# Local attention: scores by row halves, values with v held, inverted sums by way of DRAM

## Chip, cores and metric

One core of a Trainium2 chip. The metric is the device time of one execution of the whole program in microseconds; runs are compared by their median. The profile is that of one further execution.

## What is computed

The network is a chain of four blocks on 4096 tokens of 256 values. The change touches the last one, which runs twice (two layers of weights). Each layer is local attention with 8 heads of 64 and windows of 128 tokens, followed by a gated feed-forward network. Cut to the attention (all in f32):

```python
qkv = h @ wqkv                                   # h: x, half of its columns shifted by one token
q = l2norm(q) * qs;  k = l2norm(k) * ksc         # per head of 64
q, k = rotary_xpos(q, k)                         # rotation with a scale that depends on the position
sim = einsum('bhwid,bhwjd->bhwij', q * 8, look_around(k))   # a window of 128 queries sees its own and the window before
sim = where(mask, -finfo.max, sim)               # i < j or i > j + 128
out = einsum('bhwij,bhwjd->bhwid', softmax(sim), look_around(v))
x = x + out @ wo
```

## The kernel before

`window_attention` (line 106) is called once for each layer, on 32 tiles of 128 tokens; a tile is one window. Every engine has its own program, and the programs meet by semaphores alone: a `Count` is a semaphore that goes up by a fixed amount a tile, and `wait(engine, count, t, k)` waits until it has reached the k-th step of tile t. `tile_pairs` (line 72) runs a body for two tiles, then a loop over pairs, then the last two. The order of the work is therefore written out by hand, once for each engine, and each engine runs its list strictly in order.

TensorE, per tile t (lines 550 to 578): scores of pairs 0 and 1 (a pair is two heads; `scores`, line 504), transposes of the old tile's scaled values (`turn_o`, 488), scores of pair 2, transposes of the next tile's x (`turn_x`, 446), the old tile's output projection (`project_out`, 495), transposes of the probabilities of pair 0 (`pT_pair`, 513), scores of pair 3, the next tile's q and k projections (`project_qk`, 452), then transposes and values (`values`, 529) pair by pair, with the next tile's v projection, its q transposes and its k transposes between them.

A score matmul has all 128 rows: q of two heads lies on 128 partitions, and `kT` (line 137) holds k of the two heads with zeros in the other head's half, so that one matmul of 512 columns gives both heads. A value matmul holds the turned probabilities (128 x 128) and moves 64 columns of v; the result has queries on the partitions.

VectorE, per tile (lines 409 to 435): four mask pairs (`mask_pair`, line 379: add the mask, take the row maximum, make the bias; a mask pair waits for its scores and, since `masked` has two buffers, for the exps of two pairs before), the old tile's residual between them, then for the next tile rotation of q (`rotate`, 330: a cosine product, two half-width sine products and a sum), norms (353), rotation of k, normalising k and the gain of q (362), then the reciprocal of the tile's sums (426), the copy of turned k (372, two copies of 64 partitions) and the scaling of the tile's values by the inverted sums (432), one number for each query and head.

ScalarE (lines 298 to 317): exps with the sum of each row, the squares for the norms, and the copies out of PSUM (x, q, probabilities, turned values, v). GpSimd: the rotary table times the layer's scales (231) and the two powers of -0.5 for the norms (238). SP issues the loads of x, the tables and the residual, two tiles ahead, and the stores (lines 204 to 210).

## Time and profile before

| | |
|---|---|
| runs, median (lowest to highest) | 3371.63 us (3371.07 to 3374.14) |
| the profiled execution: its time / its span | 3372.15 us / 3370.4 us |
| busy of the span: TensorE, VectorE, ScalarE, GpSimd | 2949.9 (88%), 1791.6 (53%), 1154.0 (34%), 649.2 (19%) us |
| local attention, layer 0 / layer 1, from the span's start | about 1564 to 2168 us / 2460 to 3068 us |

A matmul row of a timeline merges neighbours: `x4` is four passes, each f32 matmul being two. The time behind the start is that from the first start to the last end; matmuls are pipelined and the last end is modelled, so lengths are best read from one start to the next. The brackets give idle time of the engine ahead of the row, and what ended it.

### The profile page before, as it was taken

Reading aid. Unit: us, or ns where it says so; the run is one execution under the profiler, and the core shown is the slowest. Engines: PE = TensorE matmul, PEld = TensorE weight load, DVE = VectorE, ACT = ScalarE, POOL = GpSimd, SP = SyncE. Lnnn points to the kernel's source line nnn. Section 1 sums busy time; section 2 is a strip of 40 time slices with the busy share of each in tenths; the row PEclk is TensorE's granted clock in tenths of the full one; section 3 lists DMA queues with packets and bytes.
Section 4 is the critical chain, followed back from the end, with each engine's and each line's share of the span. In section 5 each row is a group of like instructions: output and inputs, shape, how many; then the busy total and the mean of one; then the engine's idle time right before and its main releaser. Section 6 shows DMA issues by size and latency. Waiting matters only on the chain. (4 is left out here: it accounts for less than half of the span.)

```text
span 3370.4 us, 60468 instructions
## 1 busy us (share of the span) xinstructions
PE 2949.9 (88%) x19752; PEld 2122.9 (63%) x19753; DVE 1791.6 (53%) x4705; ACT 1154.0 (34%) x2610; POOL 649.2 (19%) x674
## 2 busy tenths in 40 slices
PE   4877785999999188997999999799979999997998
PEld 1456685999999166664666666545446666664554
DVE  4764445111111599996777777432247777673343
ACT  1640030222222233332555555311135555553111
POOL 0000020222222033332122221101012122121121
PEclk9989875999999599997999999899989999998999
DMA  2037651555555611112101111111021101101111
GB/s 57 29 98 208 186 172 54 185 181 178 185 178 166 201 29 33 33 33 63 35 28 35 30 33 35 60 32 37 31 65 31 35 28 35 35 28 40 60 50 35
DMA packets 194722, 258.32 MB, mean 77 GB/s; under 512 B 17050, under 2 KB 169395, under 8 KB 194486
## 3 DMA queue, kind: packets, MB, share of 16 engines
q1 hardware_dynamic: 170796, 219.08, 20.6%
q10 hardware_dynamic: 16906, 18.88, 1.9%
q0 software_dynamic: 6912, 18.88, 1.8%
q8 instruction: 72, 1.18, 0.1%
q14 instruction: 36, 0.29, 0.0%
HBM read 216.51 MB, written 40.28 MB: 76 GB/s over the span
## 5 line engine op out<-in xcount | busy, mean ns | idle before, releaser
L238 POOL TENSOR_TENSOR win_inv_norm<-win_norm,win_minus_half 128x8 f32<-128x8 f32 x128 | 215.3, 1700 | 888.1 <-DVE win_norm L360 888.1
L280 ACT ACTIVATE win_probs<-win_masked,win_bias,win_q_gain 128x256 f32<-128x256 f32 x512 | 303.8, 598 | 8.5 <-issue 8.5
L509 PE MATMUL win_ps_s<-win_kT,win_qT 128*128 128x512 f32 x512 | 262.1, 615 | 26.3 <-DVE win_kT L377 21.0
L2325 PEld LDWEIGHTS expert_ps_h<-expert_xT,first_high 128*128 128x128 f32 x2304 | 270.5, 193 | 5.5 <-issue 1.9
L2325 PE MATMUL expert_ps_h<-expert_xT,first_high 128*128 128x128 f32 x2304 | 271.1, 277 | 1.3 <-DVE expert_xT L2289 0.7
L2344 PE MATMUL expert_ps_y<-first_low,expert_hT 128*128 x1152 | 260.4, 379 | 0.0
L538 PE MATMUL win_ps_o<-win_v,win_pT 128*128 128x64 f32 x2048 | 249.9, 270 | 0.0
L538 PEld LDWEIGHTS win_ps_o<-win_v,win_pT 128*128 128x128 f32 x2048 | 243.9, 192 | 0.0
L458 PE MATMUL win_ps_qk<-last_w_qkv,win_hT 128*128 128x512 f32 x512 | 235.6, 604 | 1.4 <-issue 1.4
L387 DVE CUSTOM_DVE_ANT_0 win_masked<-win_ps_s,win_mask 128x256 f32<-128x256 f32 x512 | 196.4, 421 | 63.1 <-issue 62.6
L2344 PEld LDWEIGHTS expert_ps_y<-first_low,expert_hT 128*128 128x128 f32 x1152 | 213.6, 190 | 25.8
L765 ACT ACTIVATE ffn_act_g<-ffn_ps_g,ffn_bias_up 128x512 f32<-128x512 f32 x96 | 65.9, 686 | 425.6 <-PE ffn_ps_a L883 425.6
L893 PE MATMUL ffn_ps_y<-last_w_down,ffn_hidden 128*128 128x256 f32 (+1 forms) x768 | 190.5, 394 | 0.0
L883 PE MATMUL ffn_ps_g<-ffn_hT,last_w_up 128*128 128x512 f32 (+1 forms) x384 | 186.2, 608 | 3.6 <-issue 3.6
L2277 ACT ACTIVATE expert_hT<-expert_ps_h 128x512 f32<-128x512 f32 x144 | 86.0, 597 | 283.2 <-PE expert_ps_h L2325 283.2
L883 PE MATMUL ffn_ps_a<-ffn_hT,last_w_up 128*128 128x512 f32 (+1 forms) x384 | 181.0, 593 | 0.0
L458 PEld LDWEIGHTS win_ps_qk<-last_w_qkv,win_hT 128*128 128x128 f32 x512 | 99.1, 194 | 126.7 <-issue 126.7
L831 DVE SCALAR_TENSOR_TENSOR ffn_hidden<-ffn_ps_a,ffn_bias_up,ffn_act_g 128x512 f32<-128x512 f32 x96 | 72.0, 750 | 199.2 <-ACT ffn_act_g L765 199.2
L893 PEld LDWEIGHTS ffn_ps_y<-last_w_down,ffn_hidden 128*128 128x128 f32 (+1 forms) x768 | 135.2, 189 | 52.0 <-issue 38.8
L2289 DVE COPY expert_xT<-expert_ps_x 128x256 f32<-128x256 f32 x72 | 30.6, 425 | 255.1 <-PE expert_ps_x L2314 255.1
L525 PE MATMUL win_ps_T<-win_ident,win_probs 128*128 128x128 f32 x1024 | 154.2, 273 | 2.1 <-ACT win_pT L290 1.3
L338 DVE TENSOR_TENSOR win_by_cos<-win_ps_qk,win_rot_s 128x512 f32<-128x512 f32 x128 | 88.6, 692 | 125.0 <-ACT win_squares L255 96.1
(261 smaller groups left out, 5301.1 us busy)
## 6 DMA issues: line engine op xcount, KB each, us to landing
first_high<-expert_up SPq DMA_DIRECT2D x72, 1024.0 KB, 5.1
first_low<-taps_by_start SPq DMA_DIRECT2D x32, 576.0 KB, 4.9
first_low<-taps_by_start ACTq DMA_DIRECT2D x32, 576.0 KB, 5.2
first_low<-expert_down SPq DMA_DIRECT2D x8, 1024.0 KB
first_low<-out_rows SPq DMA_DIRECT2D x16, 512.0 KB, 8.7
win_rot<-rotary SPq DMA_DIRECT2D x64, 128.0 KB, 2.2
inner<-win_y SPq DMA_DIRECT2D x64, 128.0 KB, 1.7
ffn_x<-inner SPq DMA_DIRECT2D x16, 512.0 KB, 4.3
```

The costliest lines, as they stand in the source:

```text
L238: pool.tensor_tensor(inv_norm[:, a, :], norm2[:, a, :], minus_half[:, :], ALU.pow)\
L280: act.activation(probs[:, p % 2, j, :], masked[:, p % 2, j, :], ACT.Exp, bias=bias[:, p, j:j + 1], scale=q_gain[u][:, h:h + 1], accum_out= ...
L338: dve.tensor_tensor(by_cos[:, a, :, :], q4, tab[:, a, 0:1, :].to_broadcast([P, HEADS, HEAD_DIM]), ALU.mult)\
L387: dve.tensor_tensor_reduce(out=masked[:, p % 2, j, :], in0=ps_s[:, p % 2, j, :], in1=mask[:, which, :, :].rearrange("p a k -> p (a k)"), s ...
L458: mm = pe.matmul(ps_qk[:, a, :], hT[:, k, :], w_qkv[:, k, a * INNER:(a + 1) * INNER], start=(k == 0), stop=(k == KT - 1))
L509: pe.matmul(ps_s[:, p % 2, :, :].rearrange("q j k -> q (j k)"), qT[:, p, :], kT[:, p, :, :, :].rearrange("d j a k -> d (j a k)"), start=Tr ...
L525: mm = pe.transpose(ps_T[:, int(p == 1), n, :], probs[:, p % 2, n // 2, (n % 2) * P:(n % 2 + 1) * P], ident[:, :])
L538: mm = pe.matmul(ps_o[:, cols], pT[:, p % 2, 2 * j + a, :], v[:, a, cols], start=(a == 0), stop=(a == 1))
L883: mm = pe.matmul(bank[0:n, f % 2, :], w_up[:, k, a * HIDDEN + f * P:a * HIDDEN + f * P + n], hT[:, k, :], start=(k == 0), stop=(k == KT - 1))
L893: mm = pe.matmul(ps_y[:, b, (n % 2) * DIM:(n % 2 + 1) * DIM], hidden[0:rows(f), f, n * P:(n + 1) * P], w_down[0:rows(f), f, :], start=(f = ...
L2325: mm = pe.matmul(ps_h[:, u, n, f * P:(f + 1) * P], w_up[u][:, k, cols], xT[u][:, k, :], start=(k == 0), stop=(k == KT - 1))
L2344: mm = pe.matmul(ps_y[:, u, 0:DIM], hT[u][:, f, :], w_down[:, bass.ds((expert * FT + f) * DIM, DIM)], start=(f == 0), stop=(f == FT - 1))
```

## The change

Scores are done by eight matmuls a tile, each of 64 rows (one head of a pair) and 256 columns, in two groups of two pairs; the zeros in `kT` go, and the two heads of a pair write different PSUM banks. The values hold v (64 columns) and move the turned probabilities, so that the result has the head's 64 dimensions on half of the partitions and needs no transpose before the output projection; all 16 value matmuls of a tile stand together. Since the queries now lie along the columns, the inverted sums are turned by TensorE to 8 rows of 128, copied to SBUF, stored to DRAM and read back by two DMAs that repeat each head's row on 64 partitions. The scaling moves to the next tile, behind its masks. The transposes of the values and their copy on ScalarE go. Besides: x is turned two tiles ahead (two buffers of `hT`), q and k projections are split around the second score group, the two half-width sine products become one, the two copies of k one, and the factor 8 of q goes into the squares and the norm floor instead of an instruction of its own. The diff, cut to what the prediction speaks of:

```diff
-        kT = s.sbuf("kT", [P, PAIRS, 2, 2, P])
+        kT = s.sbuf("kT", [P, PAIRS, 2, P])
-        pT = s.sbuf("pT", [P, 2, 4, P])
-        o = s.sbuf("o", [P, INNER])
-        oT = s.sbuf("oT", [P, INNER // P, P])
+        inv_turned = [s.sbuf(f"inv_turned{u}", [HEADS, P]) for u in (0, 1)]
+        inv_wide = [s.sbuf(f"inv_wide{u}", [P, PAIRS, P]) for u in (0, 1)]
+        pT = s.sbuf("pT", [P, PAIRS, 4, P])
+        oT = s.sbuf("oT", [P, PAIRS, P])
...
+                def spread(t, u, pair):
+
+                    wait(sp, inv_sb, t)
+                    wait(sp, oT_done, t - 2)
+                    sp.dma_start(inv_rows[u], inv_turned[u][:, :]).then_inc(inv_stored[u], DMA)
+                    sp.wait_ge(inv_stored[u], (pair + 1) * DMA)
+                    for j in (0, 1):
+                        rows = inv_rows[u].rearrange("(o p j) q -> j o p q", o=1, j=2)[j]
+                        sp.dma_start(inv_wide[u][j * HEAD_DIM:(j + 1) * HEAD_DIM, :, :],
+                                     rows.to_broadcast([HEAD_DIM, PAIRS, P])).then_inc(inv_spread[u], DMA)
+
+                def step(t, u):
+                    reload(t, u)
+                    store(t - 1, 1 - u)
+                    load_res(t + 1, 1 - u)
+
+                spread(0, 0, 0)
+                with sp.Fori(0, TILES // 2 - 2) as i:
+                    step(i * 2 + 1, 1)
+                    spread(i * 2 + 1, 1, i)
+                    step(i * 2 + 2, 0)
+                    spread(i * 2 + 2, 0, i + 1)
...
                 def tile(t, u, i, more):
-                    if not first(t):
-                        turned_o(t - 1)
-                    wait(act, inv_done, t - 1)
                     exps(t, u, 0)
-                    if more:
-                        turned_h(t + 1)
                     exps(t, u, 1)
+                    if more:
+                        square(t + 1, 0)
                     pT_copy(t, 0)
                     exps(t, u, 2)
                     if more:
-                        square(t + 1)
+                        square(t + 1, 1)
                     pT_copy(t, 1)
                     exps(t, u, 3)
                     pT_copy(t, 2)
                     if more:
                         turned_q(t + 1)
                     pT_copy(t, 3)
+                    if more and not before_last(t):
+                        turned_h(t + 2, u)
                     if more:
                         keep_v(t + 1, 1 - u)
...
-                    for n, (to, of) in enumerate(((0, H2), (H2, 0))):
-                        dve.tensor_tensor(by_sin[:, a, :, to:to + H2], q4[:, :, of:of + H2],
-                                          tab[:, a, 1:2, to:to + H2].to_broadcast([P, HEADS, H2]), ALU.mult)\
-                            .then_inc(sin_done.sem, 1)
+                    dve.tensor_tensor(by_sin[:, a, :, :].rearrange("p h (b d) -> p h b d", b=2),
+                                      ps_qk[:, a, :].rearrange("p (h b d) -> p h b d", h=HEADS, b=2)[:, :, ::-1, :],
+                                      tab[:, a, 1:2, :].rearrange("p o (b d) -> p o b d", b=2).to_broadcast(halves), ALU.mult)\
+                        .then_inc(sin_done.sem, 1)
...
-                    dve.tensor_scalar(q_gain[u][:, :], inv_norm[:, 0, :], 8.0, None, ALU.mult).then_inc(gain.sem, 1)
...
-                    for j in (0, 1):
-                        half = slice(j * HEAD_DIM, (j + 1) * HEAD_DIM)
-                        dve.tensor_copy(kT[half, :, j, u, :], ps_T[half, 1, :, :]).then_inc(kT_sb.sem, 1)
+                    dve.tensor_copy(kT[:, :, u, :], ps_T[:, 0, :, :]).then_inc(kT_sb.sem, 1)
...
+                def turned_inv(t, u):
+                    wait(dve, inv_ps, t)
+                    wait(dve, oT_done, t - 2)
+                    dve.tensor_copy(inv_turned[u][:, :], ps_T[0:HEADS, 1, 0, :]).then_inc(inv_sb.sem, 1)
+
+                def scale_o(t, u, pair):
+                    dve.wait_ge(inv_spread[u], (pair + 1) * 2 * DMA)
+                    wait(dve, pv_done, t)
+                    wait(dve, y_ps, t - 1)
+                    dve.tensor_tensor(oT[:, :, :], ps_o[:, :, :], inv_wide[u][:, :, :], ALU.mult).then_inc(oT_done.sem, 1)
...
+                    mask_pair(t, u, 0, which)
+                    mask_pair(t, u, 1, which)
+                    mask_pair(t, u, 2, which)
+                    mask_pair(t, u, 3, which)
+                    if not first(t):
+                        scale_o(t - 1, 1 - u, i + u - 1)
+                    if more:
+                        rotate(t + 1, 1 - u, 0)
+                    if more:
+                        norms(t + 1)
                     if not first(t):
                         add_residual(t - 1, 1 - u, i + u - 1)
                     if more:
                         rotate(t + 1, 1 - u, 1)
+                    invert_total(t, u)
                     if more:
                         normalise_k(t + 1, 1 - u)
+                    turned_inv(t, u)
                     if more:
                         turned_k(t + 1, 1 - u)
...
+                def scores(t, b):
+
+                    if b == 0:
+                        wait(pe, s_masked, t - 1)
                     else:
+                        wait(pe, s_masked, t, 4)
+                    for p in (2 * b, 2 * b + 1):
+                        for j in (0, 1):
+                            half = slice(j * HEAD_DIM, (j + 1) * HEAD_DIM)
+                            mm = pe.matmul(ps_s[:, j, p % 2, :], qT[half, p, :],
+                                           kT[half, p, :, :].rearrange("d a k -> d (a k)"), start=True, stop=True)
+                    mm.then_inc(s_ps.sem, 1)
...
+                def values(t):
+
+                    wait(pe, v_sb, t)
+                    wait(pe, oT_done, t - 1)
+                    for p in range(PAIRS):
+                        wait(pe, pT_sb, t, p + 1)
                         for a in (0, 1):
+                            for j in (0, 1):
+                                h = 2 * p + j
+                                mm = pe.matmul(ps_o[j * HEAD_DIM:(j + 1) * HEAD_DIM, p, :], v[:, a, h * HEAD_DIM:(h + 1) * HEAD_DIM],
+                                               pT[:, p, 2 * j + a, :], start=(a == 0), stop=(a == 1))
                     mm.then_inc(pv_done.sem, 1)
+
+                def turn_inv(t, u):
+
+                    wait(pe, inv_done, t)
+                    wait(pe, pT_sb, t, 2)
+                    if not last(t):
+                        wait(pe, qT_sb, t + 1)
+                    pe.transpose(ps_T[0:HEADS, 1, 0, :], inv_total[u][:, :], ident[:, :]).then_inc(inv_ps.sem, 1)
...
                 def tile(t, u, i, more):
                     wait(pe, qT_sb, t)
                     wait(pe, kT_sb, t)
                     scores(t, 0)
+                    if more:
+                        project(t + 1, 1 - u, 0)
                     scores(t, 1)
+                    if more:
+                        project(t + 1, 1 - u, 1)
+                    pT_pair(t, 0, more)
+                    pT_pair(t, 1, more)
                     if not first(t):
                         project_out(t - 1)
                     pT_pair(t, 2, more)
                     if more:
+                        project_v(t + 1, 1 - u)
                         turn_q(t + 1)
                     pT_pair(t, 3, more)
+                    turn_inv(t, u)
                     if more:
                         turn_k(t + 1)
+                    values(t)
+                    if more and not before_last(t):
+                        turn_x(t + 2, u, i + 1)
```

## Rows read from the trace of the kernel before

**Rows 1.** Windows: start:end, length, busy time (instructions) of PE, PEld, DVE, ACT, POOL, PEclk.

```profile
1564.00:2168.00 604.00, 567.12 (x2880) 384.45 (x2880) 415.25 (x1312) 317.76 (x832) 132.52 (x100) 0.99 0.12 36
2460.00:3068.00 608.00, 569.23 (x2880) 385.44 (x2880) 415.14 (x1312) 318.99 (x833) 132.54 (x99) 0.98 0.12 36
```

**Rows 2.** Timeline of TensorE in one steady tile of layer 0: start, length, instructions.

```profile
1802.78 1.98 PE L509 MATMUL win_ps_s<-win_kT,win_qT 128*128 128x512 f32 x4 [0.39 <-DVE win_kT L377]
...
1808.30 1.02 PE L509 MATMUL win_ps_s<-win_kT,win_qT 128*128 128x512 f32 x2
1809.16 3.60 PE L458 MATMUL win_ps_qk<-last_w_qkv,win_hT 128*128 128x512 f32 x8
...
1818.29 0.63 PE L484 MATMUL win_ps_T<-win_ident,win_k_turned 128*128 128x128 f32 x4 [0.33 <-ACT win_qT L260]
1818.76 1.90 PE L538 MATMUL win_ps_o<-win_v,win_pT 128*128 128x64 f32 x16
1820.97 0.70 PE L509 MATMUL win_ps_s<-win_kT,win_qT 128*128 128x512 f32 x1 [0.31 <-DVE win_kT L377]
```

**Rows 3.** Timeline of VectorE in the same tile.

```profile
1804.08 0.06 DVE L385 MEMSET win_spare<- 128x2 f32 x1 [0.73 <-PE win_ps_s L509]
...
1805.25 0.06 DVE L385 MEMSET win_spare<- 128x2 f32 x1
...
1805.98 0.08 DVE L387 DVE_READ_ACCUMULATOR2_ANT win_top<- 128x1 f32 x1
...
1812.50 0.75 DVE L341 TENSOR_TENSOR win_by_sin<-win_ps_qk,win_rot_s 128x256 f32<-128x256 f32 x2
1813.28 0.69 DVE L350 TENSOR_TENSOR win_turned<-win_by_cos,win_by_sin 128x512 f32<-128x512 f32 x1
1813.89 1.21 DVE L356 TENSOR_REDUCE win_norm<-win_squares 128x16 f32<-128x1024 f32 x1
...
1815.24 0.69 DVE L338 TENSOR_TENSOR win_by_cos<-win_ps_qk,win_rot_s 128x512 f32<-128x512 f32 x1
...
1817.41 0.69 DVE L366 TENSOR_TENSOR win_k_turned<-win_turned,win_inv_norm 128x512 f32<-128x512 f32 x1
...
1819.44 0.19 DVE L426 RECIPROCAL win_inv_total<-win_total 128x8 f32<-128x8 f32 x1
...
1822.14 0.42 DVE L387 CUSTOM_DVE_ANT_0 win_masked<-win_ps_s,win_mask 128x256 f32<-128x256 f32 x1 [0.50 <-issue]
```

**Rows 4.** Timeline of TensorE in the chunk attention: scores by column halves.

```profile
1355.40 1.94 PE L1310 MATMUL chunk_ps_s<-chunk_kx,chunk_qT 128*64 128x512 f32 x8
1357.16 0.35 PE L1321 MATMUL chunk_ps_c<-chunk_k_mean,chunk_qT 128*64 128x8 f32 x8
```

**Rows 5.** Timeline of TensorE in the gated feed-forward network.

```profile
2307.23 1.88 PE L883 MATMUL ffn_ps_a<-ffn_hT,last_w_up 128*42 128x512 f32 x4
2309.16 1.09 PE L867 MATMUL ffn_ps_T<-ffn_ident,ffn_normed 128*128 128x128 f32 x8
2310.09 11.90 PE L893 MATMUL ffn_ps_y<-last_w_down,ffn_hidden 128*128 128x256 f32 x48
2321.92 1.55 PE L883 MATMUL ffn_ps_g<-ffn_hT,last_w_up 128*128 128x512 f32 x3
```

**Rows 6.** The page's costliest groups: busy us, mean ns, idle before and its releaser.

```profile
L280 ACT ACTIVATE win_probs<-win_masked,win_bias,win_q_gain 128x256 f32<-128x256 f32 x512 | 303.8, 598 | 8.5 <-issue 8.5
```

**Rows 7.** The page's DMA issues: count, KB of one, median us from issue to landing.

```profile
win_rot<-rotary SPq DMA_DIRECT2D x64, 128.0 KB, 2.2
inner<-win_y SPq DMA_DIRECT2D x64, 128.0 KB, 1.7
```

**Rows 8.** Timeline of the last tile of layer 0.

```profile
2148.30 1.95 PE L509 MATMUL win_ps_s<-win_kT,win_qT 128*128 128x512 f32 x4
...
2154.03 11.23 SPq L202 DMA_DIRECT2D inner<-win_y  x2
```

**Rows 9.** Windows: the long convolution, columns as in rows 1.

```profile
233.00:409.00 176.00, 130.89 (x4595) 123.63 (x4599) 86.99 (x79) 0.00 (x0) 0.00 (x0) 0.91 0.70 208
```

More of the change, by code:

```diff
@@ L185, in load_res, with store, reload @@
                     sp.dma_start(x_res[u][:, :], x_in[bass.ds(t * P + 1, P), :]).then_inc(res_loaded[u], DMA)
+                def store(t, u):
+                    wait(sp, y_done, t)
+                    sp.dma_start(x_out[bass.ds(t * P + 1, P), :], y[u][:, :]).then_inc(y_stored[u], DMA)
+                def reload(t, u):
+                    wait(sp, hT_ps, t)
+                    wait(sp, rot_ready, t)
+                    load(t + 2, u)
                 for u in (0, 1):
@@ L260, in turned_q @@
                     act.copy(qT[:, :, :], ps_T[:, 1, :, :]).then_inc(qT_sb.sem, 1)
-                def turned_o(t):
-                    wait(act, oT_ps, t)
-                    wait(act, y_ps, t - 1)
-                    act.copy(oT[:, :, :], ps_T[:, 0, :, :]).then_inc(oT_sb.sem, 1)
                 def keep_v(t, u):
@@ L470, in turn_q @@
                     wait(pe, turned_done, t, 1)
-                    if not first(t):
+                    if first(t):
+                        wait(pe, hT_sb, t)
+                    else:
                         wait(pe, pT_sb, t - 1, 2)
-                    else:
-                        wait(pe, hT_sb, t)
                     for n in range(PAIRS):
@@ L515, in pT_pair @@
                     if p == 0:
-                        wait(pe, oT_sb, t - 1)
+                        wait(pe, kT_sb, t)
                     elif p == 1:
-                        if more:
-                            wait(pe, hT_sb, t + 1)
-                        else:
-                            wait(pe, kT_sb, t)
+                        wait(pe, hT_sb, t + 1 if more else t)
+                        wait(pe, inv_sb, t - 1)
                     else:
@@ L540, in values, with project_out @@
                     mm.then_inc(pv_done.sem, 1)
-                pe.wait_ge(consts_set, 3)
+                def turn_inv(t, u):
[4 more added lines that the diff above has]
+                    pe.transpose(ps_T[0:HEADS, 1, 0, :], inv_total[u][:, :], ident[:, :]).then_inc(inv_ps.sem, 1)
+                def project_out(t):
+                    wait(pe, oT_done, t)
+                    if not last(t):
+                        wait(pe, v_sb, t + 1)
+                    for n in range(PAIRS):
+                        mm = pe.matmul(ps_v[:, 0:DIM], oT[:, n, :], w_o[:, n, :], start=(n == 0), stop=(n == PAIRS - 1))
+                    mm.then_inc(y_ps.sem, 1)
```

236 lines of the change are left out of this document (93 added, 143 removed).

## The prediction

> **What bounds the kernel now.** I first set the stretches of the two calls of the changed function side by side [rows 1]: TensorE is busy 567 of 604 us and 569 of 608 us, VectorE 415, ScalarE 318, GpSimd 133, at a granted clock of 0.99 and 0.98 (the 2.4 GHz level). Over 32 tiles that is 17.7 us of TensorE a tile, 13.0 of VectorE, 9.9 of ScalarE. Then the timeline of TensorE in one steady tile [rows 2]: from the first scores of one tile to those of the next it is 1820.97 - 1802.78 = 18.19 us, and only two gaps carry a wait (0.33 and 0.31 us). So TensorE's own work is the bound, about 17.5 us. Then VectorE in the same tile [rows 3]: it runs the tile's masks, then the next tile's rotations, norms and k, and its waits end on others. That order stays after the change, and I lay it out below, because once TensorE's work shrinks it is what is left.
>
> **TensorE after the change.** Each f32 matmul is two passes in the trace. One score matmul of 512 columns takes 1809.16 - 1808.30 = 0.86 us, so a pass of 512 columns is 0.43, of 256 columns 0.215, of 128 columns 0.107 [rows 2].
>
> Scores: four matmuls of 128 rows become eight of 64 rows by 256 columns, 16 passes of 0.215. No row shows two row halves together. Bounds: one after another 16 x 0.215 = 3.44 us a tile, what they cost now; in pairs 1.72. The nearest row is the chunk attention's, where two column halves (128 rows by 64 columns of the array) take eight passes of 512 columns in 1357.16 - 1355.40 = 1.76 us [rows 4], four times 0.43 and not eight: halves of the array run at once, in f32 too. I take pairs, 1.72; the two halves write different PSUM banks. By the Trainium skill (TensorE: Matmul & The Clock Gate, "Measured speedup vs the span model") four row tiles gained 3.07 of 4 times, which no run here shows; by that share, an estimate from the page, each group of 0.86 would be 1.12 and the total 32 us above my sum.
>
> Values: 16 matmuls with pT held and 64 columns of v moving take 32 passes a tile of (1.90 - 0.27) / 15 = 0.109 us, 0.27 being one pass's own length [rows 2]: 3.5 us. With v held and pT moving they are 32 passes of 128 columns in column halves: in pairs 16 x 0.107 = 1.72, one after another 3.43. Rows 4 show pairs for this very shape of array [rows 4]; 1.72.
>
> Turns and switches: four transposes of o go (0.44 us, about as those of k, 0.47 [rows 2]); one of the inverted sums comes (0.11). From column halves to the full array the gated FFN takes 2309.16 - 2307.23 = 1.93 us for four passes of 0.43, 0.21 too much; its 48 passes of 256 columns, with four short spells of 42 rows between, take 2321.92 - 2310.09 = 11.83 instead of 10.3, 0.37 for each way in and out [rows 5]. A tile gets two spells of row halves, one of column halves and one narrow transpose: about 1.4 us. Sum: 17.5 - 1.7 - 1.8 - 0.4 + 0.1 + 1.4 = 15.1 us a tile.
>
> **The chain that is left.** By the waits of the diff one tile takes the following, counted from its first scores [rows 2, 3]. (1) Scores of pairs 0 and 1 to the first mask: 1822.14 - 1820.97 = 1.17. (2) Masks 0 and 1, whose four heads the second score group now waits for: 1804.08 to 1805.98 + 0.08 is 1.98, with the handover 2.03; TensorE fills most of it with the q projection. (3) Second score group to mask 2: 1.17. Masks 2 and 3: 2.15 (one pair starts 1.17 after the one before). The exps of pair 0 (two of 0.60 [rows 6]) are done before mask 2 may start and cost nothing; if scores came sooner they would be late next. (4) The scaling of the old tile's values: 512 elements, 0.61 (start to start, 1813.28 to 1813.89). (5) Rotation of q: 0.61 + 0.69 + 0.61 = 1.91; the two half-width sine products (0.78) become one of 512 elements, about 0.69 with its wait. Halves read in reversed order have no row; I take the same time per element, and a doubled one would add 1.2 a tile. (6) Norms, 1813.89 to 1815.24: 1.35 (a floor by a tensor instead of a scalar, on 16 elements, changes nothing I can price). Residual 0.39, half of the 0.78. Rotation of k 1.91. Reciprocal 0.15. Normalising k and handing it over: 1818.29 - 1817.41 = 0.88. (7) TensorE: turn k 0.47, values 1.72 with 0.15 for the way in (0 to 0.21), turn x 0.22 with 0.21 for the way out, 0.18 into row halves (half of 0.37).
>
> Sum 1.17 + 2.03 + 1.17 + 2.15 + 0.61 + 1.91 + 1.35 + 0.39 + 1.91 + 0.15 + 0.88 + 0.47 + 1.87 + 0.43 + 0.18 = 16.67, against 15.1 of TensorE alone and less than 13.0 of VectorE: no engine but this chain across the two sets the pace. It may be off by half a microsecond either way; I take 16.6.
>
> **What lies beside it.** VectorE's copy of k (now one of 128 partitions, two of 64 before) and the small copy of the turned sums run under the values. The gain of q goes with its instruction and its wait for GpSimd. ScalarE loses one copy; its second square is ready some 0.1 us ahead of the norms, so it is the first to be late if ScalarE slips. TensorE comes to the transpose of the sums about 0.3 us before it must turn k; that wait on the reciprocal stands ahead of k and the values, and is next to show. GpSimd's powers start after the norm floor and end before the first bias wants them; its queue has nothing moved past it.
>
> **The detour of the inverted sums.** SP gets three more DMAs a tile: a store of 4 KB and, once it has landed, two reads of 128 KB. A store lands 1.7 us and a load of 128 KB 2.2 us after its issue [rows 7]; with three issues and the handovers I estimate 5.5 us. The sums are turned near 13.7 of this chain; the scaling wants them at 6.5 of the next tile, 16.6 + 6.5 - 13.7 = 9.4 us later. So it is hidden, with 4 us to spare. SP waits for its store ahead of the loads of tile t+3, which TensorE wants over 10 us later. In the last tile nothing hides it: from its first scores to the end of the last store's issue it is 2154.03 + 11.23 - 2148.30 = 17.0 us now [rows 8], and I expect about 3.5 more in each layer. The start of a layer loses about half a microsecond of k copies.
>
> **Sum.** 31 periods a layer, two layers: 62 x (18.19 - 16.6) = 98.6 us less, 7 more at the ends, 1 less at the starts: 3372.15 - 98.6 + 7 - 1 = 3279.5, against the profiled execution's own time, 0.5 us above the median of the runs. I say 3279.
>
> **Rivals.** Row halves one after another. Place: the two score groups, both on the chain. Price: 0.86 each, period 18.3, 62 x 0.1 + 6 = 13 us slower: 3385. It turns the sign once the two groups together cost 1.5 us more than in pairs. For it: no row shows row halves at once, and the FFN's 42-row spells have no partner. Against: column halves do it [rows 4]. 0.10.
>
> Weights not hidden. If loads of v (64 columns, 0.054 us at the rate of rows 2) stood between the passes of a half, a pair would cost 0.16, the values 2.56, the total 53 us more: 3332. For it: 32 loads come with short passes. Against: the values now pair a load of 128 columns with 0.054 us of moving in 0.109 [rows 2], no more than twice the moving, and rows 4 leave no gap between pairs. 0.07. By that mechanism the Trainium skill (TensorE: Matmul & The Clock Gate, Part 3, "The mechanism") lets a weight load overlap a running matmul only in another row group; rows 4 disagree, as their column halves share one.
>
> The detour comes late. Beyond 9.4 us it sets the period, beyond 11 the kernel is slower; at 12 us the period is 19.1 and the time 3434. For it: the store must land in DRAM before it is read, in 512 pieces of 512 B. Against: 1.7 and 2.2 us in rows 7. 0.04.
>
> TensorE is the bound after all, the chain being shorter than laid out: 15.1 us a tile, 3372 - 192 + 6 = 3186. For it: I let no two steps of VectorE overlap more than the trace shows. Against: each wait stands in the diff. 0.06.
>
> The clock: the long convolution, TensorE busy 131 of 176 us, kept 0.91 [rows 9]; at that, the 4.7 us of TensorE in the chain would take 0.5 more, 29 us in all, which is inside the range.
>
> **How the numbers follow.** The forecast has 0.70; its own range is 3235 to 3325 (half a microsecond a tile either way, and the clock upwards). Small things that cancel it to no change have 0.03. A measurement here can tell about 0.2%, 7 us, from no change. Faster: forecast, weights and TensorE bound, 0.83; same 0.03; slower: row halves and detour, 0.14. The range, 3225 to 3345, takes in the weights and leaves out TensorE as the bound, row halves one after another and the late detour, 0.20 together.
>
> **What would show it.** The tile's period near 16.6 in TensorE's timeline; the score matmuls in two groups, each followed by something else 0.9 to 1.1 us later (1.7 or more: the first rival); the values in 1.8 to 2.1 (2.6: the second); VectorE's scaling with no idle time before it that ends on a DMA (else the third); TensorE waiting before the second score group on masks, and before k on VectorE. TensorE never idle, or a granted clock below 0.9 in these stretches, would make the argument wrong.

## The result and the profile after

| | before | after |
|---|---|---|
| median of the runs compared | 3371.35 us (4 runs, 3365.56 to 3374.14) | 3319.16 us (4 runs, 3317.42 to 3323.40) |
| ratio, 95% interval | | 0.9849 [0.9832, 0.9866] |
| profiled execution: time / span | 3372.15 / 3370.4 us | 3320.08 / 3318.3 us |

The kernel is 52 us faster; 92 were forecast. Nearly all of the miss lies in one place, the period of the tile (the time from one tile's first scores to the next tile's). The windows of the two layers after the change, with the columns of [rows 1]:

```profile
1564.00:2140.00 576.00, 495.43 (x3033) 310.75 (x3034) 375.64 (x1215) 295.51 (x800) 140.11 (x101) 0.98 0.18 52
2430.00:3020.00 590.00, 501.41 (x3059) 314.32 (x3057) 376.87 (x1217) 296.89 (x801) 140.20 (x102) 0.98 0.17 52
```

TensorE is busy 495.43 us in 32 tiles of layer 0, 15.5 a tile (15.1 were added up), at a clock of 0.98. From the first issue of a layer to its last store it is 577 us each time; before it was 600 and 605. The layers lose 51 us together, so nearly all the gain is there.

The timeline of TensorE in one steady tile, which answers to [rows 2]:

```profile
1811.67 1.13 PE L533 MATMUL win_ps_s<-win_kT,win_qT 64*128 64x256 f32 x8
1812.73 1.98 PE L494 MATMUL win_ps_qk<-last_w_qkv,win_hT 128*128 128x512 f32 x4
1814.65 1.13 PE L533 MATMUL win_ps_s<-win_kT,win_qT 64*128 64x256 f32 x8
...
1822.36 1.98 PE L501 MATMUL win_ps_v<-last_w_qkv,win_hT 128*128 128x512 f32 x4 [1.35 <-DVE win_y L440]
1824.18 0.60 PE L512 MATMUL win_ps_T<-win_ident,win_turned 128*128 128x128 f32 x4
1824.61 0.60 PE L547 MATMUL win_ps_T<-win_ident,win_probs 128*128 128x128 f32 x4
1825.54 0.27 PE L570 MATMUL win_ps_T<-win_ident,win_inv_total 128*8 128x128 f32 x1 [0.33 <-ACT win_qT L294]
1825.94 0.66 PE L520 MATMUL win_ps_T<-win_ident,win_k_turned 128*128 128x128 f32 x4
1826.53 1.97 PE L560 MATMUL win_ps_o<-win_pT,win_v 128*64 128x128 f32 x32
1828.42 0.33 PE L486 MATMUL win_ps_T<-win_ident,win_x 128*128 128x128 f32 x1
...
1828.79 1.13 PE L533 MATMUL win_ps_s<-win_kT,win_qT 64*128 64x256 f32 x8
```

Scores stand in two groups of eight passes, each followed 1.06 us later by a projection: pairs, with the switch. The 32 passes of the values take 1828.42 - 1826.53 = 1.89 us. And one row was not laid out: the v projection (L501) of the next tile waits 1.35 us for VectorE's residual (L440). The waits of layer 0 by line and releaser, with total, count and longest, have it in each steady tile:

```profile
PE win_ps_v L501 <- DVE win_y L440: 40.7, 30, 1.4
```

This tile is 17.12 us long, the next one 17.5; the two kinds alternate. In the longer kind the second score group waits 0.25 us for the masks; why only there was not tried. Between the value groups of the 2nd and the 31st tile it is (2120.70 - 1618.73) / 29 = 17.31 us a tile in layer 0 and 17.31 in layer 1. Before it was 18.22 and 18.27 by the same reading, and 16.6 was forecast.

VectorE in the same tile, which answers to [rows 3]:

```profile
1812.86 0.42 DVE L411 CUSTOM_DVE_ANT_0 win_masked<-win_ps_s,win_mask 128x256 f32<-128x256 f32 x1 [2.66 <-issue]
...
1815.84 0.42 DVE L411 CUSTOM_DVE_ANT_0 win_masked<-win_ps_s,win_mask 128x256 f32<-128x256 f32 x1 [1.05 <-ACT win_probs L309]
...
1817.83 0.69 DVE L434 TENSOR_TENSOR win_oT<-win_ps_o,win_inv_wide 128x512 f32<-128x512 f32 x1
1818.44 0.68 DVE L364 TENSOR_TENSOR win_by_cos<-win_ps_qk,win_rot_s 128x512 f32<-128x512 f32 x1
1819.04 0.68 DVE L367 TENSOR_TENSOR win_by_sin<-win_ps_qk,win_rot_s 128x512 f32<-128x512 f32 x1
...
1820.45 1.22 DVE L384 TENSOR_REDUCE win_norm<-win_squares 128x16 f32<-128x1024 f32 x1
...
1821.88 0.42 DVE L440 TENSOR_TENSOR win_y<-win_ps_v,win_x_res 128x256 f32<-128x256 f32 x1
1822.22 0.68 DVE L364 TENSOR_TENSOR win_by_cos<-win_ps_qk,win_rot_s 128x512 f32<-128x512 f32 x1
...
1824.20 0.20 DVE L423 RECIPROCAL win_inv_total<-win_total 128x8 f32<-128x8 f32 x1
1824.37 0.69 DVE L394 TENSOR_TENSOR win_k_turned<-win_turned,win_inv_norm 128x512 f32<-128x512 f32 x1
```

The scaling (L434) has no idle time ahead of it, so the detour by DRAM is hidden. The normalised k starts at 1824.37 and ends 0.69 later; with the handover TensorE could turn it at about 1825.25. It does so at 1825.94. In the longer tile that follows it is 1843.45 - 1841.80 = 1.65 us from one to the other.

The page's DMA issue of the new reads, with the columns of [rows 7], and then rows of the timeline of the last tile of layer 0, which answers to [rows 8]:

```profile
win_inv_wide<-inv_rows SPq DMA_DIRECT2D x128, 128.0 KB, 3.1
```

```profile
2122.60 1.13 PE L533 MATMUL win_ps_s<-win_kT,win_qT 64*128 64x256 f32 x8
...
2139.08 0.69 DVE L434 TENSOR_TENSOR win_oT<-win_ps_o,win_inv_wide 128x512 f32<-128x512 f32 x1 [5.00 <-DMA win_inv_wide<-inv_rows]
...
2139.83 3.64 PE L577 MATMUL win_ps_v<-last_w_o,win_oT 128*128 128x256 f32 x8 [4.17 <-DVE win_oT L434]
...
2143.96 0.35 SPq L193 DMA_DIRECT2D inner<-win_y  x1
```

The reads of the spread sums land 3.1 us after their issue, not 2.2. In the last tile nothing hides the detour: the scaling waits 5.00 us, and the output projection behind it, for which TensorE had stood idle 4.17 us, takes 3.64 us instead of the 1.99 of a steady tile. The granted clock from 2139 to 2144 us was 0.66. The tile is 2143.96 + 0.35 - 2122.60 = 21.7 us long, 4.7 more than before. In layer 1 the last tile takes 3016.27 + 0.36 - 2995.99 = 20.6 us, where it took 3066.14 + 0.35 - 3048.10 = 18.4 before: 2.2 more.

### The profile page after: what moved, and what is told of

It is laid out like the page before. It is cut to its first block and busy times, and to the rows that moved or that the text cites. A ratio compares the mean times of both kernels' runs of the same rounds, so it can differ in the third digit from the quotient of the medians.

```text
span 3318.3 us, 60912 instructions
## 1 busy us (share of the span) xinstructions
PE 2808.3 (85%) x20072; PEld 1975.9 (60%) x20073; DVE 1713.3 (52%) x4513; ACT 1110.2 (33%) x2546; POOL 664.9 (20%) x678
## 5 line engine op out<-in xcount | busy, mean ns | idle before, releaser
L271 POOL TENSOR_TENSOR win_inv_norm<-win_norm,win_minus_half 128x8 f32<-128x8 f32 x128 | 232.0, 1831 | 811.1 <-ACT win_probs L309 803.3
L309 ACT ACTIVATE win_probs<-win_masked,win_bias,win_inv_norm 128x256 f32<-128x256 f32 x512 | 302.4, 593 | 90.7 <-DVE win_bias L417 90.7
L494 PE MATMUL win_ps_qk<-last_w_qkv,win_hT 128*128 128x512 f32 x512 | 260.0, 632 | 1.1 <-issue 1.1
L501 PE MATMUL win_ps_v<-last_w_qkv,win_hT 128*128 128x512 f32 x256 | 126.5, 617 | 81.4 <-DVE win_y L440 81.4
L316 ACT COPY win_pT<-win_ps_T 128x512 f32<-128x512 f32 x256 | 148.9, 582 | 91.5 <-PE win_ps_T L547 91.4
L533 PE MATMUL win_ps_s<-win_kT,win_qT 64*128 64x256 f32 x1024 | 147.5, 407 | 11.5 <-DVE win_top L411 10.6
L494 PEld LDWEIGHTS win_ps_qk<-last_w_qkv,win_hT 128*128 128x128 f32 x512 | 89.4, 194 | 109.2 <-issue 109.2
L547 PEld LDWEIGHTS win_ps_T<-win_ident,win_probs 128*128 128x128 f32 x1024 | 122.0, 141 | 45.6 <-issue 35.0
L547 PE MATMUL win_ps_T<-win_ident,win_probs 128*128 128x128 f32 x1024 | 144.6, 274 | 4.4 <-ACT win_probs L309 2.8
```

Of the source, the lines that this page charges most:

```text
L271: pool.tensor_tensor(inv_norm[u][:, a, :], norm2[:, a, :], minus_half[:, :], ALU.pow)\
L309: act.activation(probs[:, p % 2, j, :], masked[:, p % 2, j, :], ACT.Exp, bias=bias[:, p, j:j + 1], scale=inv_norm[u][:, 0, h:h + 1], accum ...
L316: act.copy(pT[:, p, :, :], ps_T[:, int(p == 1), :, :]).then_inc(pT_sb.sem, 1)
L494: mm = pe.matmul(ps_qk[:, a, :], hT[u][:, k, :], w_qkv[:, k, a * INNER:(a + 1) * INNER], start=(k == 0), stop=(k == KT - 1))
L501: mm = pe.matmul(ps_v[:, :], hT[u][:, k, :], w_qkv[:, k, 2 * INNER:3 * INNER], start=(k == 0), stop=(k == KT - 1))
L533: mm = pe.matmul(ps_s[:, j, p % 2, :], qT[half, p, :], kT[half, p, :, :].rearrange("d a k -> d (a k)"), start=True, stop=True)
```

## The experiments

**The wait that was not laid out.** Two runs take it away in different ways. The first puts the q transposes ahead of the v projection on TensorE:

```diff
                     if more:
-                        project_v(t + 1, 1 - u)
                         turn_q(t + 1)
+                        project_v(t + 1, 1 - u)
```

> TensorE turns q before it projects v, so that the turn falls into the idle time ahead of the v projection; nothing else moves. Theory (the residual, on which the v projection waits, puts v, the turns and the narrow transpose on the chain ahead of k): k is turned about 0.5 us sooner in each tile, period 17.3 to about 16.8, total 3320 - 62 x 0.5 = about 3288. Rival 1 (VectorE's own steps are longer than laid out and set the period): no change, 3319. Rival 2 (the detour of the inverted sums sets it): no change.

Measured: 3288.17 us (3282.71 to 3292.59), 0.9759 [0.9740, 0.9778] of before. TensorE's timeline:

```profile
1825.35 0.66 PE L512 MATMUL win_ps_T<-win_ident,win_turned 128*128 128x128 f32 x4
1826.76 1.98 PE L501 MATMUL win_ps_v<-last_w_qkv,win_hT 128*128 128x512 f32 x4 [0.75 <-DVE win_y L440]
...
1829.86 0.66 PE L520 MATMUL win_ps_T<-win_ident,win_k_turned 128*128 128x128 f32 x4 [0.57 <-ACT win_pT L316]
```

The q transposes run in the old gap. The mean period is 16.79, so 62 x 0.52 = 32 us less; 31 were measured. k is now turned behind a copy of the last pair's probabilities.

The second moves VectorE's residual ahead of the norms, so that the v projection is released sooner:

```diff
-                    if more:
-                        norms(t + 1)
                     if not first(t):
                         add_residual(t - 1, 1 - u, i + u - 1)
+                    if more:
+                        norms(t + 1)
```

> VectorE adds the residual before the norms instead of after them. Theory (the wait on the residual): v is projected about 1 us sooner, while VectorE stalls some 0.3 us for the output projection and hands on k that much later; k is turned about 0.4 us sooner than now, total about 3295. Rival 1 (VectorE's own steps set the period): the stall of 0.3 us adds, 3319 + 62 x 0.3 = about 3338. Rival 2 (the detour): no change.

Measured: 3285.58 us (3280.66 to 3287.41), 0.9751 [0.9735, 0.9768]:

```profile
1826.07 1.99 PE L501 MATMUL win_ps_v<-last_w_qkv,win_hT 128*128 128x512 f32 x4 [0.24 <-DVE win_y L440]
...
1829.52 0.27 PE L570 MATMUL win_ps_T<-win_ident,win_inv_total 128*8 128x128 f32 x1 [0.60 <-DVE win_inv_total L423]
1830.26 0.65 PE L520 MATMUL win_ps_T<-win_ident,win_k_turned 128*128 128x128 f32 x4 [0.47 <-DVE win_k_turned L394]
```

The wait for the residual falls from 1.35 to 0.24 us, the mean period to 16.76, 62 x 0.55 = 34 us less; 33.6 were measured. TensorE now waits for k itself (L394), as the forecast had it. Both runs point to the same wait, and the rivals that leave the time unchanged or raise it fall.

The third lets the v projection come last, so that the copy of the last pair's probabilities is made under it:

```diff
                     if more:
-                        project_v(t + 1, 1 - u)
                         turn_q(t + 1)
                     pT_pair(t, 3, more)
+                    if more:
+                        project_v(t + 1, 1 - u)
                     turn_inv(t, u)
```

> The v projection of the next tile stands behind the q transposes and the last pair's probabilities, ahead of the inverted sums. Theory: TensorE's waiting room for the residual is then empty of work that the chain wants, and the tile is VectorE's chain again. With the q transposes alone moved, k was normalised at 1829.38 and TensorE turned it at 1829.86, behind a copy of the last pair's probabilities; here that copy is made under the v projection, so k is turned about 0.25 to 0.3 us sooner. Period 16.95 - 0.3 = 16.65, the chain as it was first added up (16.67), and about 62 x 0.3 = 18 us less than with the q transposes alone: 3270. Rival: the remaining difference of that chain lies in masks and exps and not in TensorE's order; then the period stays at 16.9 and the time at 3285 to 3290.

Measured: 3273.67 us (5 runs, 3272.48 to 3275.85), 0.9722 [0.9709, 0.9735]:

```profile
1829.52 0.66 PE L547 MATMUL win_ps_T<-win_ident,win_probs 128*128 128x128 f32 x4 [0.99 <-ACT win_pT L316]
...
1831.74 0.27 PE L570 MATMUL win_ps_T<-win_ident,win_inv_total 128*8 128x128 f32 x1
1832.13 0.65 PE L520 MATMUL win_ps_T<-win_ident,win_k_turned 128*128 128x128 f32 x4
```

In the expectations of this run and of the two under the faster version below, periods are those of the longer kind of tile; this one is 16.68. The mean is 16.52, 0.79 less than in the changed kernel: 62 x 0.79 = 49 us, and 45 were measured. TensorE's wait (0.99, for a copy by ScalarE) is now where it costs little, and k is turned 0.83 us after its normalisation began (1832.13 - 1831.30 in VectorE's timeline; 0.88 was forecast). With this order of TensorE alone, the chain takes about what the prediction had added up.

**Row halves.** Scores as before the change, on 128 rows with zeros, and with them the two copies of k of 64 partitions (left out of the cut below); all else as changed:

```diff
...
-                        for j in (0, 1):
-                            half = slice(j * HEAD_DIM, (j + 1) * HEAD_DIM)
-                            mm = pe.matmul(ps_s[:, j, p % 2, :], qT[half, p, :],
-                                           kT[half, p, :, :].rearrange("d a k -> d (a k)"), start=True, stop=True)
+                        mm = pe.matmul(ps_s[:, p % 2, :, :].rearrange("q j k -> q (j k)"), qT[:, p, :],
+                                       kT[:, p, :, :, :].rearrange("d j a k -> d (j a k)"), start=True, stop=True)
```

> Scores alone as before the change: k of the two heads with zeros in the other head's rows, matmuls of 128 rows and 512 columns, two for each group, and two copies of k of 64 partitions; all else as changed. Theory: both score groups lie on the chain in full and the row halves run in pairs. A group is then four passes of 0.43 = 1.72 us and needs no switch, where it takes 1.06 with its switch: 0.66 for each group, 1.32 a tile, period 18.6, 62 x 1.32 = 82 us more: 3401. If the second group hides half under the masks, 3360. Rival: row halves bring nothing on the chain (the scores wait for other engines anyway); then the time stays within 15 us of the changed kernel.

Measured: 3413.86 us (3407.55 to 3418.20), 1.0137 [1.0121, 1.0152] of before:

```profile
1825.99 1.88 PE L533 MATMUL win_ps_s<-win_kT,win_qT 128*128 128x512 f32 x4
1827.71 1.88 PE L496 MATMUL win_ps_qk<-last_w_qkv,win_hT 128*128 128x512 f32 x4
1829.82 1.98 PE L533 MATMUL win_ps_s<-win_kT,win_qT 128*128 128x512 f32 x4 [0.22 <-DVE win_top L413]
1831.64 1.88 PE L496 MATMUL win_ps_qk<-last_w_qkv,win_hT 128*128 128x512 f32 x4
```

A group takes 1.72 and 1.82 us. The mean period is 18.83, 62 x 1.52 = 94 us more, and 95 were measured. Row halves are worth that; the two groups alone are (1.72 - 1.06) + (1.82 - 1.06) = 1.42 us longer, nearly all of it. Without row halves the change would lose.

Whether the halves run at once was asked by their order. First, within a score group both lower halves, then both upper ones:

```diff
-                    for p in (2 * b, 2 * b + 1):
-                        for j in (0, 1):
+                    for j in (0, 1):
+                        for p in (2 * b, 2 * b + 1):
```

> The same eight score matmuls, but in each group the two of the lower rows first and then the two of the upper rows, and not in turns. Theory: halves run at once only where neighbours in the list lie on different halves. A group is then 0.43 alone, 0.43 in which the second of the lower and the first of the upper run together, and 0.43 alone, 1.29 us instead of 0.86: 0.43 for each group, 0.86 a tile, 53 us more: 3372. If nothing runs together, 1.72 a tile, 107 us more: 3426. Rival: the order does not matter, as the two halves have queues of their own; then the time stays within 10 us of the changed kernel.

Measured: 3322.06 us (3317.38 to 3323.67), 0.9862 [0.9847, 0.9877]: no difference, and my theory that only neighbours pair is wrong. That left open whether a pass of 64 rows is simply short. So a half was put alone on the array, one half of each group ahead of the projection and the other behind it:

```diff
...
-                    scores(t, 0)
+                    scores(t, 0, 0)
                     if more:
                         project(t + 1, 1 - u, 0)
-                    scores(t, 1)
+                    scores(t, 0, 1)
+                    scores(t, 1, 0)
                     if more:
                         project(t + 1, 1 - u, 1)
+                    scores(t, 1, 1)
```

> In each score group the two matmuls of the lower rows stand ahead of the q or k projection and the two of the upper rows behind it, so that a row half is alone on the array. Only the length of such a spell is wanted, from its first score to the projection's start; the time is longer, as the masks wait for the projection. Theory one: row halves gain by running at once. A half alone is then four passes of 0.215 = 0.86 us, with the switch 1.06, as long as both halves together now. Theory two: a pass of 64 rows takes half the time by itself and nothing runs at once, which would also explain that the order of the halves made no difference. A half alone is then 0.43, with the switch 0.63.

One profiled run, 3906.91 us; TensorE's timeline, the second group of one tile and the first group of the next:

```profile
1857.37 2.07 PE L532 MATMUL win_ps_s<-win_kT,win_qT 64*128 64x256 f32 x4 [2.15 <-DVE win_top L411]
1859.37 3.78 PE L494 MATMUL win_ps_qk<-last_w_qkv,win_hT 128*128 128x512 f32 x4
1863.08 1.41 PE L532 MATMUL win_ps_s<-win_kT,win_qT 64*128 64x256 f32 x4
...
1878.02 1.13 PE L532 MATMUL win_ps_s<-win_kT,win_qT 64*128 64x256 f32 x4
1879.08 1.98 PE L494 MATMUL win_ps_qk<-last_w_qkv,win_hT 128*128 128x512 f32 x4
```

A half alone takes 1879.08 - 1878.02 = 1.06 us to the projection's start, as long as both halves together. The starts of the single passes in the trace leave no other reading: a half's passes follow each other by 0.216 us both there and in the changed kernel, and in the changed kernel each has one of the other half beside it, 0.007 us later. So the halves run at once. The rest of the time is read below, under the clock.

**Values.** All lower halves of a tile first, then all upper ones:

```diff
-                    for p in range(PAIRS):
-                        wait(pe, pT_sb, t, p + 1)
-                        for a in (0, 1):
-                            for j in (0, 1):
+                    wait(pe, pT_sb, t)
+                    for j in (0, 1):
+                        for p in range(PAIRS):
+                            for a in (0, 1):
```

> The 16 value matmuls of a tile in another order: all eight of the lower half of the array's columns, then all eight of the upper half. Theory (halves run at once only where neighbours in the order use different halves): values 1.9 to about 3.6 us a tile, 62 x 1.7 = 105 us slower, about 3425. Rival (the halves overlap whatever the order, or the gain came from shorter weight loads alone): values stay below 2.2 us, within 20 us of 3319.

Measured: 3400.97 us (3399.51 to 3404.77), 1.0093 [1.0076, 1.0110] of before:

```profile
1823.55 3.33 PE L560 MATMUL win_ps_o<-win_pT,win_v 128*64 128x128 f32 x32
1826.81 0.33 PE L486 MATMUL win_ps_T<-win_ident,win_x 128*128 128x128 f32 x1
```

The values take 3.26 us instead of 1.89: 62 x 1.37 = 85 more, and 82 were measured. The same within a pair, four passes of one half and then four of the other:

```diff
                     for p in range(PAIRS):
                         wait(pe, pT_sb, t, p + 1)
-                        for a in (0, 1):
-                            for j in (0, 1):
+                        for j in (0, 1):
+                            for a in (0, 1):
```

> The same value matmuls pair by pair as in the changed kernel, but within a pair the two of the lower half first and then the two of the upper half: four passes of one half, four of the other. Theory one: a pass runs beside its neighbour only, so that each change of half brings together about the 1.6 passes that came together in the run with all lower halves first (3.43 - 3.26 = 0.17 us); seven changes give 7 x 0.17 = 1.2 off 3.43, values of 2.2 to 2.4 us and 20 to 30 us more than the changed kernel: 3340 to 3350. Theory two: some passes of one half can stand in line while the other half starts, as the scores with four and four passes suggest; then the values stay at 1.9 and the time within 5 us of the changed kernel.

Measured: 3322.31 us (3318.95 to 3324.50), 0.9854 [0.9839, 0.9869]:

```profile
1806.73 2.02 PE L560 MATMUL win_ps_o<-win_pT,win_v 128*64 128x128 f32 x32
1808.68 0.33 PE L486 MATMUL win_ps_T<-win_ident,win_x 128*128 128x128 f32 x1
```

1.95 us: nearly nothing lost. Column halves run at once too; with four passes of a half in a row they still do, with 16 hardly. The single passes of the run with 16 in a row show where it ends: they start 0.109 us apart, and only around the change of halves do eight start in 0.39 us (1824.91 to 1825.30). The other half's first pass starts there when three of the first half are still to start, and so it does with four in a row, in the values and in the scores of the run above. Lengths between 4 and 16 were not tried.

**The detour.** The small store made and waited for twice, and five times:

```diff
-                    sp.dma_start(inv_rows[u], inv_turned[u][:, :]).then_inc(inv_stored[u], DMA)
-                    sp.wait_ge(inv_stored[u], (pair + 1) * DMA)
+                    for n in (1, 2):
+                        sp.dma_start(inv_rows[u], inv_turned[u][:, :]).then_inc(inv_stored[u], DMA)
+                        sp.wait_ge(inv_stored[u], (pair * 2 + n) * DMA)
```

> SP stores the turned inverted sums twice, waiting for each, before it reads them back: one more landing, about 1.3 us by the trace after the change, in each tile. Theory (the detour has nearly 4 us to spare): no change in the steady tiles and one landing more at the end of each layer, 3319 to 3324. Rival 2 (the detour sets the period): 62 x 1.3 = 80 us slower, about 3400.

Measured: 3321.64 us (3319.02 to 3323.01), 0.9858 [0.9841, 0.9874]: hidden. With `range(1, 6)` and `pair * 5` in place of the 2:

> The small store of the turned inverted sums is made and waited for five times instead of once. In the changed kernel the store is issued at 1809.03, the reads at 1810.27 and 0.63 later, and a read lands 3.1 us after its issue: 1814.0; the scaling starts at 1817.83. So the way has 3.8 us to spare by this reading. With the store made twice, each further store took 1.23 us and the time did not move. Theory: four more stores take 4.9 us, 1.1 more than is to spare; VectorE's scaling then waits for the read in each tile, and the period grows by 1.1: 62 x 1.1 = 68 us, and 4.9 more in each last tile, 10 us: 3397. Rival: the reads land as early as I took before the run, 2.2 us, so that the spare time is 4.7 us; then about 0.2 a tile and the two last tiles, 3340. If the way never decides, only the last tiles show it: 3329.

Measured: 3392.02 us (3390.57 to 3396.36), 1.0075 [1.0059, 1.0092] of before. VectorE's timeline:

```profile
1826.87 0.69 DVE L435 TENSOR_TENSOR win_oT<-win_ps_o,win_inv_wide 128x512 f32<-128x512 f32 x1 [1.16 <-DMA win_inv_wide<-inv_rows]
```

The scaling waits for the reads in each tile, here 1.16 us (88.7 us in 64 tiles); 73 us more than the changed kernel, 78 expected. So the way has about 3.8 us to spare.

**A faster version.** On top of the run with the v projection last, whose edit is not shown again, two places were tried for the transposes of x, which stand between the values and the next scores. First, behind the v projection (the waits that guard the buffer which x shares with the inverted sums change with it and are left out):

```diff
...
                     if more:
                         project_v(t + 1, 1 - u)
+                    if more and not before_last(t):
+                        turn_x(t + 2, u, i + 1)
                     turn_inv(t, u)
...
                     values(t)
-                    if more and not before_last(t):
-                        turn_x(t + 2, u, i + 1)
```

> As the run with the v projection behind the probabilities, and x of two tiles on is turned behind the v projection, where TensorE waits for k, and no longer between the values and the next scores. Theory: what stands on TensorE between the values and the next tile's first scores is on the chain in full. From the first transpose of x to the first scores it is 1828.79 - 1828.42 = 0.37 us now; the direct step from column halves to row halves may keep up to 0.18 of it. Period 16.65 - 0.2 to 0.37 = 16.3 to 16.45, and 12 to 23 us less than the run without it: 3247 to 3258. Rival: the transposes only push the inverted sums and k back by as much, and the time stays within 4 us of that run.

Measured: 3287.45 us (5 runs, 3282.14 to 3289.13), 0.9757 [0.9743, 0.9770], 14 us more than without it:

```profile
1832.44 0.27 PE L486 MATMUL win_ps_T<-win_ident,win_x 128*128 128x128 f32 x1
...
1833.29 0.27 PE L572 MATMUL win_ps_T<-win_ident,win_inv_total 128*8 128x128 f32 x1 [0.46 <-ACT win_hT L282]
1833.40 0.63 PE L520 MATMUL win_ps_T<-win_ident,win_k_turned 128*128 128x128 f32 x4
```

The inverted sums must not be written over x before ScalarE has copied it, and wait 0.46 us for that; k stands behind them. From the end of the v projection to k it is 1833.40 - 1832.44 = 0.96 us instead of 1832.13 - 1831.74 = 0.39. The 0.38 saved at the other end does not pay for that: both theory and rival missed, as the loss is larger than the rival's. The mean period is 16.67, so 62 x 0.15 = 9 of the 14 us lie in the tiles; where the rest lies was not asked. Second, between k and the values:

```diff
                         turn_k(t + 1)
-                    values(t)
                     if more and not before_last(t):
                         turn_x(t + 2, u, i + 1)
+                    values(t)
```

> As the run with the v projection behind the probabilities, with x of two tiles on turned between k and the values. It waits there for VectorE's copy of the inverted sums, which is done before k is turned, and not for ScalarE. Theory: only the order of full array, column halves and row halves changes. The two transposes cost 0.22 us ahead of the values and nothing is left between the values and the scores but one direct step, which took 1819.00 - 1817.11 = 1.89 us with the values where the way by x took 1818.29 - 1816.02 = 2.27. Period 16.68 - (2.27 - 1.89) + 0.22 = 16.52, 62 x 0.16 = 10 us less than the run without it: 3264. Rival: the transposes wait for the copy of the inverted sums, or the switch is paid on the way in instead; then the time is that of the run without it within 4 us, or a few us longer.

Measured: 3264.72 us (5 runs, 3262.22 to 3267.59), 0.9683 [0.9670, 0.9697]:

```profile
1826.15 0.27 PE L486 MATMUL win_ps_T<-win_ident,win_x 128*128 128x128 f32 x1
...
1826.46 1.97 PE L560 MATMUL win_ps_o<-win_pT,win_v 128*64 128x128 f32 x32
1828.36 1.13 PE L533 MATMUL win_ps_s<-win_kT,win_qT 64*128 64x256 f32 x8
```

No wait is added, and the values go straight over into the scores. The mean period is 16.36. This is the fastest version here, 107 us below the kernel before by this ratio and 54 below the changed one.

## Why the prediction was right in direction and 40 us short

**What held.** The bound passes from TensorE to the chain across TensorE and VectorE. Scores in pairs (a group of 1.06 with its switch), values 1.89 (1.72 and 0.15 were taken), the scaling 0.61, the way to the masks 1.19 (1.17). The sine products read in reversed order take 0.68, as 512 elements in plain order do, so the doubled price does not arise. The detour takes 5.6 us from the turning of the sums (5.5): 0.62 to the store's issue (1825.54 to 1826.16), and 5.0 from there: a tile earlier SP issues the store at 1809.03 and the reads at 1810.27 and 0.63 later, and 3.1 after that it is 1814.0. It has 3.8 to spare (4), but that the sum came out is luck, as two of its parts were mis-sized and partly cancel: the store lets the reads go after 1.24 us (1.7 taken), and they land after 3.1 (2.2). The clock stayed at 0.98.

Of the signs that were named two did not appear as stated. In the steady tiles of layer 0 (1620 to 2110 us) TensorE never waits for VectorE's k, and ahead of the second score group it waits for masks in every other tile only (14 times, 3.5 us in all).

By the Trainium skill (TensorE: Matmul & The Clock Gate, "Measured speedup vs the span model") four row tiles gained 3.07 of 4 times. These runs, with two halves in f32, show no such loss: one half alone and both together take 1.06 us.

**What failed.** The step is the sentence that TensorE comes to the transpose of the sums 0.3 us before it must turn k. No row or sum was given for it: 15.1 us of TensorE's work stood against a chain of 16.67, and the list was not followed in order. Measured, the sums are turned at 1825.54, 0.29 us after the time at which k could be turned (1825.25). The v projection needs the residual to be done, because both use `ps_v`. The change puts the residual behind the norms, and behind the v projection stand the q transposes, the last pair's probabilities, the sums and k. In the tile shown:

| step of the chain | forecast | measured |
|---|---|---|
| first scores to first mask, masks 0 and 1 to the second group | 3.20 | 1.19 + 1.79 = 2.98 |
| second group to mask 2, masks 2 and 3 | 3.32 | 1.19 + 1.99 = 3.18 |
| scaling, rotation of q, norms | 3.87 | 0.61 + 2.01 + 1.43 = 4.05 |
| residual, rotation of k, reciprocal | 2.45 | 0.34 + 1.98 + 0.17 = 2.49 |
| normalising k to its transpose | 0.88 | 1825.94 - 1824.37 = 1.57 |
| k, values, x, to the next scores | 2.95 | 0.59 + 1.89 + 0.37 = 2.85 |
| sum | 16.67 | 17.12 |

One row is out, by 0.69 us (0.77 in the longer kind of tile). All others together are 0.24 less than forecast here. Over both kinds of tile it is 17.31 against 16.67: 0.64 a tile, 62 x 0.64 = 40 us. The first three experiments show the cause: each moves one step, shortens this wait or leaves nothing urgent behind it, and gives back 31, 34 and 45 us.

**Smaller terms.** I had rounded 16.67 down to 16.6, 4 us too little. Against this, the period before was 18.24 over both layers and not the 18.19 of one tile, 3 us more gain. By these terms the miss would be 41 us; it is 40. The last tiles cost 4.7 and 2.2, and 2 x 3.5 were forecast; that they add up to 7 is luck. The output projection at the end of layer 0 went from 1.99 to 3.64 us, and that at the end of layer 1 was slow before too, at 3.42 (granted clock 0.66 from 3062 to 3067 us), and is 3.01 now; neither was foreseen.

**The range.** Half a microsecond a tile is 31 us, and the clock term 29. By these the range would be 3248 to 3339; the stated 3235 to 3325 does not follow from its own terms. With the half microsecond alone it would end at 3310. The period missed by more than that, and the clock did not fall, so the measured 3319 lies inside the range by an allowance for things that did not happen: luck.

**The rivals.** Row halves one after another: excluded by the half that stood alone, and the run on 128 rows shows the price, a kernel slower than before. Weights not hidden: the values would have taken 2.56. The late detour: hidden, and reached only with five stores; its price was summed wrongly besides, as 12 us would give a period of 16.6 + 12 - 9.4 = 19.2 and not 19.1. TensorE as the bound: it waits 1.35 us a tile.

## What to carry to other kernels

When the bound moves from one engine to a chain, lay out each engine's list in order against the chain, the engine with time to spare too: its spare time lies where its waits put it, and what stands behind a wait is late even if the sum fits. A buffer shared by two uses (`ps_v` here) is such a wait, and moving a step on the engine that frees it moves the other's whole list. An order that lets the spare engine wait with nothing behind it that the chain wants is a few lines of edit, and was worth 45 us here, where the change itself was worth 52.

## What the hardware did that I had not expected

The order of the halves does not matter for four passes in a row, and costs nearly all of the gain for 16: score groups 1.07 and 1.06 us, values 1.95 and 1.89, but 3.26 with 16 in a row.

The clock fell in the run with the halves split. There TensorE waits 2.15 us for masks; the half behind it then takes 1859.37 - 1857.37 = 2.00 us instead of 1.06, and the projection 3.71 instead of 1.92, the 1.2 GHz level. Its windows row in layer 0, columns as above:

```profile
1800.00:2000.00 200.00, 168.04 (x695) 98.56 (x694) 85.19 (x288) 69.26 (x187) 29.23 (x21) 0.80 0.11 32
```

The granted clock is 0.80 there, so the time of that run is not a price of the split alone. Which of its waits brought it down was not tried. In the steady tiles of the changed kernel, with waits of 1.35 us, it was 1.00 (1620 to 2110 us); it fell in the last tile, where TensorE had waited 1.85 us ahead of the second score group (0.71 from 2124 to 2129 us) and 4.17 us ahead of the output projection (0.66 from 2139 to 2144 us).
